# Graph attention over a sparse adjacency matrix: the order of a step changed on four engines

## What was changed

In each step VectorE now takes the row maximum of group v-3 ahead of the key selection of group v-1, and attended and rows of a group follow in the same step. TensorE runs the probabilities, the hidden rows and the values ahead of the offsets, and all key pieces ahead of the scores. ScalarE follows the same order. GpSimd's first adjacency load waits for the small weights and the entity embeddings, and x is loaded from SyncE's queue behind the weights. The tail is written anew, with the first table piece ahead of the last group's selection, and GpSimd's first four early gathers ahead of the last nine of layer 0.

```
 sync:      after the a1s loads:  + sp.dma_start(xs, x_v)          (removed from scalar)
 load_tile: + if n == 0: pool.wait_ge(in_small, 128); pool.wait_ge(in_ent, 16)
 gpsimd:    - gather_first(7); wait piece_out[0]; gather_early(0..7)
            + wait piece_out[0]; gather_early(0); gather_first(7); gather_early(1..7)

 tensor step(v)                           vector step(v)
 - codes 0                                - edges 0
 - keep_busy_wide(4)                      - rows(v-4)
 - codes 1                                - edges 1
 - hidden_t, hidden_w (v-4)               - best_keys(v-1)
 - offsets(v-1)                           - guards(v-3)
 - probs(v-3)                             - places(v-1)
 - entry_list(v-1)                        - edges 2
 - codes 2                                - expand(v-1)
 - values(v-3); keep_busy(6)              - edges 3
 - codes 3                                - decode(v-1)
 - key piece 0                            - masked(v-2)
 - scores(v-2)                            - attended(v-3)
 - key pieces 1, 2
 + codes 0                                + edges 0
 + probs(v-3)                             + guards(v-3)
 + hidden_t, hidden_w (v-4)               + best_keys(v-1)
 + values(v-3); keep_busy(8)              + edges 1
 + offsets(v-1)                           + places(v-1)
 + codes 1                                + edges 2
 + codes 2                                + expand(v-1)
 + entry_list(v-1)                        + attended(v-3)
 + codes 3                                + edges 3
 + key pieces 0, 1, 2                     + decode(v-1)
 + scores(v-2)                            + masked(v-2)
                                          + rows(v-3)
 scalar step(v)
 - codes 0, 1; center, hidden, values (v-4); exps, probs (v-3); codes 2, 3; elu(v-3); keys; relu(v-2)
 + codes 0; exps, probs (v-3); hidden, values (v-4); codes 1, 2; elu(v-3); codes 3; keys; relu(v-2); center(v-3)

 vector tail (g = 8)
 - rows(4) best_keys(7) guards(5) places(7) expand(7) decode(7) roots/scaled(piece 0) masked(6) attended(5)
 -   guards(6) rows(5) masked(7) guards(7) attended(6) rows(6) flag roots/scaled(1) attended(7) rows(7) roots/scaled(2)
 + roots/scaled(piece 0) guards(5) best_keys(7) places(7) attended(5) expand(7) rows(5) decode(7) masked(6)
 +   guards(6) attended(6) rows(6) masked(7) flag roots/scaled(1) guards(7) attended(7) rows(7) roots/scaled(2)
```

More of the change, by code:

```diff
@@ L351, in _ @@
                 sp.dma_start(a1s[:, 1 - c:2 - c], a1[c * F:(c + 1) * F, :]).then_inc(in_small, 16)
+            sp.dma_start(xs[:, :, :], x_v).then_inc(in_x, 16)
             for n, (q0, q1) in enumerate(TABLE_PIECES):
@@ L366, in load_tile @@
         def load_tile(pool, n):
+            if n == 0:
+                pool.wait_ge(in_small, 128)
+                pool.wait_ge(in_ent, 16)
             if n == AHEAD:
@@ L398, in _, with gather_early @@
                     gather_first(pool, (n - first_gather) // GT)
-            for q in range((TILES - first_gather - 1) // GT + 1, GROUPS):
+            for q in range((TILES - first_gather - 1) // GT + 1, GROUPS - 1):
                 gather_first(pool, q)
-            pool.wait_ge(piece_out[0], 16)
-            for q in range(GROUPS):
+            def gather_early(q):
                 pool.wait_ge(nv_done[0], q + 1)
                 gather(1, q, range(GT), early_in, N // 2)
+            pool.wait_ge(piece_out[0], 16)
+            gather_early(0)
+            gather_first(pool, GROUPS - 1)
+            for q in range(1, GROUPS):
+                gather_early(q)
             for n in range(1, len(TABLE_PIECES)):
@@ L528, in step @@
                 tile_codes(v, 0)
[L529 to L533, removed]
+                if has(v, LAG_R):
+                    pe_probs(pe, 0, v - LAG_R)
                 if has(v, LAG_H):
@@ L536, in step @@
                     hidden_w(v - LAG_H)
+                if has(v, LAG_R):
+                    pe_values(pe, 0, v - LAG_R, rows(v - LAG_R))
+                    keep_busy(8)
                 if has(v, LAG_B):
                     offsets(v - LAG_B)
-                if has(v, LAG_R):
-                    pe_probs(pe, 0, v - LAG_R)
+                tile_codes(v, 1)
+                if isinstance(v, int) and v == 1:
+                    value_sums(1)
+                tile_codes(v, 2)
                 if has(v, LAG_B):
@@ L542, in step @@
                     entry_list(v - LAG_B)
[L543 to L548, removed]
                 tile_codes(v, 3)
-                key_piece(v, 0)
+                for n in range(len(PIECES)):
+                    key_piece(v, n)
                 if has(v, LAG_T):
                     pe_scores(pe, 0, v - LAG_T)
-                key_piece(v, 1)
@@ L554, in step, with waiting @@
-                key_piece(v, 2)
             rolled(pe, 0, GROUPS, step, 4)
             g = GROUPS
+            def waiting(done):
+                pe.wait_ge(v1_copied, done)
+                keep_busy_wide(4)
+            pe_probs(pe, 0, g - 3)
             hidden_t(g - 4)
             hidden_w(g - 4)
+            pe_values(pe, 0, g - 3, rows(g - 3))
+            waiting(g - 3)
             offsets(g - 1)
             entry_list(g - 1)
-            pe_probs(pe, 0, g - 3)
-            pe_values(pe, 0, g - 3, rows(g - 3))
@@ L565, in _ @@
-            pe.wait_ge(v1_copied, g - 3)
-            keep_busy_wide(8)
             pe_scores(pe, 0, g - 2)
-            keep_busy_wide(8)
+            hidden_t(g - 3)
             pe_probs(pe, 0, g - 2)
[L571 to L574, removed]
+            hidden_w(g - 3)
             pe.wait_ge(neg_ready[0], g - 2)
             pe_values(pe, 0, g - 2, rows(g - 2))
-            hidden_w(g - 3)
+            waiting(g - 2)
@@ L580, in _ @@
             pe.wait_ge(over_ready, 1)
             nc.tensor.matmul(flags_row, over[:, 1:2], ident, start=True, stop=True).then_inc(overT_ready, 1)
+            pe_scores(pe, 0, g - 1)
+            hidden_t(g - 2)
+            hidden_w(g - 2)
             pe_probs(pe, 0, g - 1)
@@ L584, in _ @@
             pe_values(pe, 0, g - 1, rows(g - 1))
[L585 to L589, removed]
+            waiting(g - 1)
+            waiting(g - 1)
+            hidden_t(g - 1)
+            hidden_w(g - 1)
             pe.wait_ge(flag_ready, 1)
@@ L656, in _ @@
             act.dma_start(emb, ent_v).then_inc(in_ent, 16)
-            act.dma_start(xs[:, :, :], x_v).then_inc(in_x, 16)
             act.wait_ge(in_ent, 16)
@@ L703, in step @@
                 copy_codes(v, 0)
[L704 to L710, removed]
                 if has(v, LAG_R):
@@ L713, in step @@
                     act_probs(act, 0, v - LAG_R)
+                if has(v, LAG_H):
+                    copy_hidden(v - LAG_H)
+                    copy_values(v - LAG_H)
+                if isinstance(v, int) and v == 1:
+                    hidden_tiles()
+                copy_codes(v, 1)
+                if isinstance(v, int) and v == 1:
+                    act.wait_ge(sum_ready, 1)
+                    nc.scalar.copy(sumV[0][:, :], column_sums).then_inc(sum_copied, 1)
                 copy_codes(v, 2)
@@ L717, in step @@
                     act.wait_ge(scores0_ready, 1)
[L718 to L721, removed]
                 if has(v, LAG_R):
                     act_elu(act, 0, v - LAG_R)
-                copy_keys(v, 0)
-                copy_keys(v, 1)
-                copy_keys(v, 2)
+                copy_codes(v, 3)
+                for n in range(len(PIECES)):
+                    copy_keys(v, n)
                 if has(v, LAG_T):
                     act_relu(act, 0, v - LAG_T)
+                if has(v, LAG_R):
+                    act_center(v - LAG_R)
             rolled(act, 0, GROUPS, step, 4)
             g = GROUPS
-            act_center(g - 4)
+            act_exps(act, 0, g - 3)
+            act_probs(act, 0, g - 3)
             copy_hidden(g - 4)
             copy_values(g - 4)
-            act_exps(act, 0, g - 3)
-            act_probs(act, 0, g - 3)
+            act_elu(act, 0, g - 3)
+            act_center(g - 3)
             act_relu(act, 0, g - 2)
-            act_elu(act, 0, g - 3)
+            copy_hidden(g - 3)
             act_exps(act, 0, g - 2)
             act_probs(act, 0, g - 2)
[L741 to L744, removed]
             copy_values(g - 3)
-            act_probs(act, 0, g - 1)
             act_elu(act, 0, g - 2)
             act_center(g - 2)
+            act_relu(act, 0, g - 1)
             copy_hidden(g - 2)
             copy_values(g - 2)
+            act_exps(act, 0, g - 1)
+            act_probs(act, 0, g - 1)
             act_elu(act, 0, g - 1)
@@ L1065, in step @@
                 tile_edges(v, 0, k)
[L1066 to L1070, removed]
+                if has(v, LAG_R):
+                    if isinstance(v, int) and v == LAG_R:
+                        dve.wait_ge(sum_copied, 1)
+                        dve.wait_ge(hidden_ready, 1)
```

(25 more changed lines are left out.)

## What the kernel has to compute

```
h = relu(layernorm(x))                      # x: 4096 x 64
x = x + elu(softmax(mask(leaky(s1 + s2), adj)) @ entity_embs + h)      # layer 0
h = relu(layernorm(x))
x = x + elu(softmax(mask(leaky(t1 + t2), adj)) @ (h @ W1))             # layer 1
```

## The kernel as it stood

| What | Value |
|---|---|
| profiled execution, its time and its span | 418.58 us and 416.8 us |
| busy: TensorE, VectorE, ScalarE, GpSimd | 270.9, 285.3, 154.5, 179.6 us |
| one step of the loop, from the hidden transposes (L516) at 176.13 us to those at 203.39 us | 27.26 us |
| VectorE in the step from 152.51 to 180.59 us: its waits of over 0.3 us | 0.73, 0.74 and 0.33 us |
| VectorE's conversion of one tile of adj (L960), mean | 1.234 us |
| six keep_busy products (L445) at 160.96 us | 1.46 us |
| best_keys of the last group begins; last values product of layer 0 ends | 253.29 us; 303.31 us |
| first mask of layer 1 (L828) | 340.97 us |
| adjacency tile, from issue to landing, median | 14.3 us |

### Profiler output for the unedited kernel

How to read it: one execution, slowest core, us unless ns; L and a number is a source line. 1 busy time by engine, 2 the same in 40 slices (tenths; PEclk the granted TensorE clock), 3 DMA queues, 4 the chain that set the end, 5 groups by cost and what they waited for, 6 DMA issues and landing times.

```text
span 416.8 us, 7142 instructions
## 1 busy us (share of the span) xinstructions
PE 270.9 (65%) x2364; PEld 212.1 (51%) x2364; DVE 285.3 (68%) x998; ACT 154.5 (37%) x375; POOL 179.6 (43%) x184
## 2 busy tenths in 40 slices
PE   0011641483859869588697794796972788989990
PEld 0011521363637658476485573664842347778770
DVE  0049766968678887888888886765566155988752
ACT  3000103110124451651634525426651017767750
POOL 2021110064651834816427043077777777771000
PEclk9999999999999959969779596566866889999995
DMA  8969999406999789499595000041123111121010
GB/s 245 207 125 224 249 215 215 88 18 110 215 183 217 153 150 217 84 200 209 98 216 127 6 12 18 2 75 26 28 52 52 30 23 25 28 51 22 14 39 16
DMA packets 19570, 44.65 MB, mean 107 GB/s; under 512 B 11730, under 2 KB 12754, under 8 KB 15188
## 3 DMA queue, kind: packets, MB, share of 16 engines
q0 software_dynamic: 9216, 38.43, 46.6%
q10 hardware_dynamic: 5552, 4.23, 3.3%
q1 hardware_dynamic: 4772, 1.62, 1.9%
HBM read 74.61 MB, written 3.21 MB: 187 GB/s over the span
## 4 chain that ended last, share of the span: by engine, by line
PE 38%; DVE 23%; ACT 13%; issue 10%; POOL 6%; DMA 6%; ACTq 1%; SPq 1%; DVEq 1%
PE sums L438 9%; POOL Vrows L359 6%; PE work L430 6%; PE kbank L507 6%; DMA a1s<-in_L_gnn_a_dram 5%; ACT attn L623 4%; PE work L421 4%; ACT attn L637 3%; DVE slots L970 3%; ACT keys L679 2%; PE kbank L524 2%; DVE edges L960 2%; PE kbank L504 2%; DVE attn L839 2%; PE low L491 2%
## 5 line engine op out<-in xcount | busy, mean ns | idle before, releaser
L359 POOL DMA_INDIRECT Vrows<-value_table,idx_all x144 | 155.9, 1083 | 109.8 <-DVE idx_all L1038 68.0
L376 POOL DMA_DIRECT2D A<-in_adj_dram x32 | 23.1, 740 | 87.5 <-DMA A<-in_adj_dram 63.1
L438 PE MATMUL sums<-Vrows,attn 128*128 (+1 forms) x384 | 49.3, 288 | 7.4 <-ACT attn L637 7.4
L438 PEld LDWEIGHTS sums<-Vrows,attn 128*128 128x128 f32 x384 | 47.4, 203 | 12.0 <-issue 6.4
L450 PE MATMUL kbank<-before 128*128 128x512 bf16 x176 | 51.5, 437 | 0.5 <-ACT s L693 0.5
L670 ACT COPY codes<-low 128x320 f32<-128x320 f32 x32 | 13.4, 436 | 97.1 <-PE low L475 97.1
L630 ACT ACTIVATE attn<-attn,nguard 128x384 f32<-128x384 f32 x64 | 34.2, 607 | 24.6 <-DVE nguard L807 24.6
L475 PEld LDWEIGHTS low<-code_w,edges 128*128 128x128 bf16 x1024 | 32.1, 102 | 21.1 <-DVE edges L960 17.6
L623 ACT ACTIVATE attn<-work,s 128x384 f32<-128x384 f32 x64 | 32.0, 585 | 28.7 <-PE work L421 28.6
L475 PE MATMUL low<-code_w,edges 128*128 128x10 bf16 x1024 | 31.3, 168 | 16.4 <-DVE edges L960 16.1
L960 DVE TENSOR_SCALAR edges<-A 128x4096 bf16<-128x4096 bf16 x32 | 39.2, 1234 | 3.0 <-DMA A<-in_adj_dram 2.0
(11 more groups left out here) (164 smaller groups left out, 415.0 us busy)
## 6 DMA issues: line engine op xcount, KB each, us to landing
A<-in_adj_dram POOLq DMA_DIRECT2D x32, 1024.0 KB, 14.3
Vrows<-value_table,idx_all POOLq DMA_INDIRECT x144, 2.4
value_table<-V ACTq DMA_DIRECT2D x1, 1056.0 KB, 13.6
attn<-n_L_gnn_entity_embs_dram ACTq DMA_DIRECT2D x1, 1024.0 KB, 7.3
out_dram<-out_tiles ACTq DMA_DIRECT2D x8, 128.0 KB, 2.0
value_table<-V SPq DMA_DIRECT2D x1, 528.0 KB, 6.8
value_table<-V SPq DMA_DIRECT2D x2, 264.0 KB, 3.9
cst<-const_tables_dram SPq DMA_DIRECT2D x1, 483.0 KB
```

The costliest lines, as they stand in the source:

```text
L359: nc.gpsimd.indirect_dma_start(out=Vrows[:, q, c, :], out_offset=None, in_=tab[L][0:reach, :], in_offset=bass.IndirectOffsetOnAxis(ap=idx_ ...
L438: last = nc.tensor.matmul(nps[:, t, :], PT[:, c * GT + t, :], got[:, min(c * GT + t, OWN * GT), :], start=(c == 0), stop=(c == CH - 1))
```

## On the chip

The kernel now needs 16.3% more time.

The changed kernel takes 16.3% longer: the ratio to the kernel before is 1.163, 95% interval 1.158 to 1.169. The median of its ten timed executions is 490.8 us against 417.58. Some executions, and most of this kernel's, are disturbed and a few per cent longer, and all ratios leave those out; 1.163 corresponds to about 485 us. The profiled execution took 480.04 us, with a span of 478.1 us.

A forecast was written before the change was run, and what follows sets the result against it. VectorE was taken to set the pace in the five attention steps, so a new order could win back only its waits. Head, loop and tail summed to 417.6 - 8 + 22 + 3 = 435 us, 8 times in 10 between 414 and 449.

The forecast's parts named there:

- +22: Whole loop: four steps (v = 4 to 7) give +20 us, step 3, without hidden work, +2.
- The head: Start: small weights, loaded first, land near 11 us, not 24.9; the fourth adj tile needs the same bytes: -8 us, not -14.
- +5 us for a step of the loop: Attention steps: VectorE waits 4 to 6 us, about 1 us more for the relu, less 1.5 us of old waits.
- old waits: VectorE's waits in a step before the change: less than 2 us in all, 1.5 us taken off the step's loss.
- The offsets: Loop step: TensorE's chain takes 13.4 us (12 at higher-clock hidden work), VectorE is ready after 7.7: waits 4 to 6 us.
- The relu: Loop step: scores now stand behind all key pieces, so VectorE waits about 1 us more for their relu.
- The tail: End: work ahead of the last decode costs about 7 us, four early gathers give back 5; with a more serial end, +3.
- more serial end: Tail: named beside the 7 us lost and 5 us given back, without its own size; all together +3 us.
- The strongest way to the other side: TensorE's chain nearly hides behind best_keys; loop +3 us, tail nothing, head gains 10: 411 us; faster by over 0.3%: 0.19.

## Review

### Why the prediction was wrong

The forecast was slower, 435 us with a range of 414 to 449 us. The direction was right. The time, 16.3% up or about +68 us in place of +17, lies far outside.

**Main cause.** The loop, and after it the tail, not the head. Its order put more of TensorE's chain between two things VectorE waits for, and much of that chain then ran at the lower level of TensorE's clock. In the changed kernel a step took 35.8 to 41.0 us, against 27.3, with VectorE busy for the same 23.3 us, waiting up to 9.6 us for the offsets and 5.6 to 5.8 us for the relu of the scores. The largest single cause that was isolated is the move of the scores behind all key pieces: made alone in the kernel before it cost 26 to 29 us (ratio 1.070, 1.063 to 1.077), with steps of 34.1 us. Putting the selection and the offsets back ahead of the row maximum and the values, in the changed kernel, gave back about 25 us and left steps of 34.15 us, as long as those with the scores moved alone.

**The sum, by parts.** Load order alone -9 us; late scores alone about +29 (by the ratio); the row maximum and the values ahead of the offsets about +25; the new tail about +20. That is +65 against +68 measured. The four were measured on different kernels, so that they add is an observation and not a proof; the kernel with load order, tail and late scores but the old selection order should by them take 418 - 9 + 20 + 29 = 458 us and took 459.2. The profiled executions divide the loss alike: -7.7 us up to the first key selection (46.59 against 54.27 us), +53.4 from there to the last group's selection (252.4 against 199.0), where the forecast had +22, +21.9 from there to the first mask of layer 1 (109.6 against 87.7), and -6.3 behind it (69.5 against 75.8), a gain that the forecast did not have and no run explains.

**The head.** Forecast: -8 us, since the weights land sooner but the fourth adjacency tile needs the same bytes. Measured alone: -9. Right, and the trace fits the reason given: the weights came 16.8 us sooner, the first key selection only 7.9, with VectorE now waiting for adjacency tiles, 4.2 us for the fourth.

**The step that failed: +5 us for a step of the loop, priced with TensorE's durations at the higher level of its clock.** The forecast added 4 to 6 us of waiting for the offsets and "about 1 us more for the relu of the scores" and took off 1.5 us of old waits. In the two steps that ran wholly at the lower level the waits were 9.6 and 5.6 us. Less the 1.8 us of old waits that is 13.4 us, and the steps were 13.7 us longer (41.0 against 27.3). So the form of the sum held, and both its terms were mis-sized.

- The offsets. The chain ahead of them was put at 13.4 us, with values of 2.9 and keep-busy products of 1.9 us. Where these two ran so (2.89 and 1.89 us, in the step of 35.8 us at a clock of 0.69) the wait was 4.5 us, as forecast. Where they took 5.39 and 3.62 us it was 9.6 us. In the loop's five steps with values these took 5.4, 3.3, 2.8, 5.3 and 5.3 us. With the offsets moved ahead of the values the kernel took 463.2 us and this wait was gone.
- The relu. It was 5.6 to 5.8 us in place of about 1. The three key pieces and the scores ahead of it took 2.08, 2.08, 1.22 and 2.77 us, against 1.16, 1.16, 0.71 and 1.47 in the kernel before, 3.7 us more in all. At the higher level the wait would have been about 2 us, by an estimate from these rows.

**What the forecast did not see: the order moved the clock.** With the scores alone moved behind the key pieces, steps grew by 6 to 7 us. Against a step of 28.08 us before, 3.7 us came from values and keep-busy products that now ran at the lower level, and 3.1 us from the step's end, with 0.5 for the third key piece at the lower level and 2.3 for the relu's wait for the scores; 0.8 us were won between the key pieces. The Trainium skill, "TensorE: Matmul & The Clock Gate", section "HAM oscillation — how this bites in real kernels", tells of a kernel in which TensorE falls back to the lower level while it waits for a DMA, so that each block of work starts slow. The traces agree that every step pays again: with late scores each step began with about 18 us at the lower level. They differ in what TensorE waited for, which is ScalarE here, for at most 2.9 us; and in the changed kernel the clock stayed at 0.50 through a whole step of 41.0 us, in which TensorE was busy for 30.5 us.

**Filling the waits.** 32 more keep-busy products a step, placed mostly in TensorE's waits, raised the clock to between 0.72 and 0.84 and gave some 24 us of the 68, though the longer chain stayed. The four keep-busy products that the change removed were not the reason: without them the kernel before took the same time (ratio 1.003, 1.000 to 1.007), and putting them back where the scores were late brought nothing (1.109 against 1.103).

**The tail.** Forecast: +3 us. With the old tail behind the new loop the kernel took 462.3 us, which makes the new tail about +20 us. The forecast counted what was put ahead of the last decode and named a "more serial end", but let the two together weigh 3 us. The new tail runs groups 6 and 7 one behind the other: from the last selection (last `max` at 255.7 and 301.4 us) to the values of group 7 (300.43 and 362.62 us) it took 44.7 us before and 61.2 us after, with TensorE at a clock of 0.55 to 0.58.

**The strongest way to the other side.** It was a loop that adds only 3 us because TensorE runs at the higher clock throughout. The clock entered the forecast on this side alone; it went the opposite way, for which the forecast had no term and no room in its range.

**What stays open.** Why the clock rises 8 to 10 us after TensorE resumes in the kernel before, and only after 18 us with late scores, is not settled: TensorE's longest wait in the step is 2.9 us in both, and its order of work up to the values is the same. The runs show that the late rise goes with the late scores, not by which rule. Nor was the kernel with the selection put back run with its scores put back too, so what else in the new loop costs time, the hidden rows behind the probabilities for one, is not known apart.

### What to carry to other kernels

When a change reorders work on TensorE, ask of each duration you take from the old trace at which level of the clock it was measured, and sum the new chain at the lower level too; where the two sums lie on either side of the time of the busiest engine, the range must hold both. An operation that fills a pause between two hand-overs (here the scores, while ScalarE copied the keys) is worth more than its own length: moved behind them it delayed its consumer, and the values and a key piece ran at the lower clock as well. Independent parts of a bundle should be timed alone; here a gain of 9 us in the load order was hidden by losses eight times its size.

### What the runs showed of the hardware

- A whole step passed at the lower level of TensorE's clock, 1.2 GHz: 41.0 us, TensorE busy for 30.5 us of them, granted clock 0.50, its longest wait 4.5 us. The Trainium skill, "TensorE: Matmul & The Clock Gate", section "Part 1: The HAM clock gate", says that the lower level is the default and that activity releases it. The traces agree in that the clock rose within each step of the kernel before; in this step of the changed kernel it did not.
- The same sequence of work after the same wait of 2.9 us reached the higher level after 8 to 10 us in one kernel and after 18 us in another, in at least three steps of each loop.
- With late scores, and with the selection order put back, the steps of the loop repeated to 0.1 us (34.12 and 34.15 us). In the changed kernel they didn't: 37.2 us at a clock of 0.64, 35.8 us at 0.69, then twice 41 us at 0.50.
- Two weight loads of 0.2 KB landed 19.9 us after their issue with adjacency loads of 1 MB beside them, and 3.4 to 3.7 us after it with the first adjacency load held back until they had landed.
